# GpSimd's queue issues the spread reads of the neighbour indices

**Profile.** How to read it: one execution, slowest core, us unless ns; L and a number is a source line. 1 busy time by engine, 2 the same in 40 slices (tenths; PEclk the granted TensorE clock), 3 DMA queues, 4 the chain that set the end, 5 groups by cost and what they waited for, 6 DMA issues and landing times.

```text
span 1647.4 us, 39221 instructions
## 1 busy us (share of the span) xinstructions
PE 1475.5 (90%) x13854; PEld 694.2 (42%) x13854; DVE 1150.8 (70%) x3432; ACT 950.8 (58%) x1958; POOL 708.2 (43%) x741
## 2 busy tenths in 40 slices
PE   6999799999989988888889889898989898889985
PEld 2444445555544433344344434444444444444432
DVE  3222123333326988888888988898989888888996
ACT  0010256666646766666666666666666666666763
POOL 2000245656535545444444444444454444444432
PEclk9999679999978999999999999999999999999998
DMA  8777324444424444444444444444444444444443
GB/s 135 150 144 135 80 60 109 105 107 110 104 68 113 101 118 117 117 118 117 117 117 126 123 119 123 115 125 114 124 117 119 118 124 117 122 118 117 122 109 83
DMA packets 232483, 188.49 MB, mean 114 GB/s; under 512 B 177536, under 2 KB 204416, under 8 KB 232320
## 3 DMA queue, kind: packets, MB, share of 16 engines
q1 hardware_dynamic: 232320, 186.34, 47.0%
HBM read 155.74 MB, written 30.51 MB: 113 GB/s over the span
## 4 chain that ended last, share of the span: by engine, by line
DMA 32%; PE 31%; SPq 19%; DVE 13%; issue 3%; POOL 1%; ACT 0%; ACTq 0%; POOLq 0%
DMA idx_d<-idx 25%; PE bank L808 10%; SPq L302 8%; DMA idxb<-idx_d 6%; SPq L295 4%; PE bank L848 4%; PE bank L831 4%; DVE top L733 4%; PE bank L856 3%; PE bank L840 3%; SPq L287 3%; PE bank L863 3%; DVE idx L720 3%; DVE onehot L726 2%; DVE t L715 2%
## 5 line engine op out<-in xcount | busy, mean ns | idle before, releaser
L505 ACT ACTIVATE gel<-bank 112x512 f32<-112x512 f32 x784 | 406.1, 601 | 240.6 <-PE bank L994 240.3
L733 DVE TENSOR_REDUCE top<-gel 112x256 f32<-112x2048 f32 x196 | 444.4, 2267 | 0.9 <-ACT gel L505 0.9
L994 PE MATMUL bank<-onehot,pb 64*48 64x512 bf16 x4704 | 313.9, 402 | 97.9 <-DVE onehot L726 97.6
L384 POOL TENSOR_TENSOR rest<-pf,pb 128x192 f32<-128x192 f32 x196 | 133.2, 680 | 576.4 <-ACT pf L498 576.4
L355 POOL TENSOR_TENSOR rs<-ve,mhalf 112x16 f32<-112x16 f32 x56 | 162.5, 2901 | 294.0 <-DVE ve L643 294.0
L994 PEld LDWEIGHTS bank<-onehot,pb 64*48 64x48 bf16 x4704 | 125.3, 103 | 349.7 <-issue 261.4
L981 PE MATMUL bank<-yb,wq 25*48 25x512 f32 x3136 | 246.1, 606 | 3.8 <-ACT gel L505 3.8
L726 DVE TENSOR_SCALAR onehot<-idxb,par 128x2048 bf16<-128x2048 uint16 x196 | 153.7, 784 | 116.0 <-DMA idxb<-idx_d 115.3
L808 PE MATMUL bank<-xrows,toep 120*120 120x448 f32 x384 | 161.5, 582 | 13.4 <-DVE xrows L576 13.4
L720 DVE FIND_INDEX8 idx<-t,bank 128x8 uint16<-128x64 f32 x784 | 160.7, 223 | 0.0
L656 DVE TENSOR_TENSOR hn<-bank,hcs 128x448 f32<-128x448 f32 x56 | 35.0, 625 | 177.5 <-PE bank L848 177.5
(11 more groups left out here) (83 smaller groups left out, 1944.1 us busy)
## 6 DMA issues: line engine op xcount, KB each, us to landing
idxb<-idx_d SPq DMA_DIRECT2D x392, 256.0 KB, 3.9
xrows<-in_x SPq DMA_DIRECT2D x24, 392.0 KB
xrows<-conv_d SPq DMA_DIRECT2D x112, 84.0 KB
xt<-in_x SPq DMA_DIRECT2D x112, 84.0 KB
x_d<-x1o SPq DMA_DIRECT2D x112, 84.0 KB
ht<-x_d SPq DMA_DIRECT2D x112, 84.0 KB
xt<-x_d SPq DMA_DIRECT2D x56, 168.0 KB, 3.3
out<-x1o SPq DMA_DIRECT2D x112, 84.0 KB
```

What stands on the lines that cost most here:

```text
L384: nc.gpsimd.tensor_tensor(rest[:, :], pf[:, m % 2, :], part[:, 0, :], ALU.subtract).then_inc(s["rest_done"], 1)
L505: nc.scalar.activation(gel[:, k, t, :, :].rearrange("p i k -> p (i k)"), bank[0:GR, EB[t], :], ACT.Gelu).then_inc(s["gel_done"], 1)
L733: nc.vector.tensor_reduce(top[:, k, :, :], gel[:, k, :, :, :], axis=mybir.AxisListType.X, op=ALU.max).then_inc(s["top_done"], 1)
L994: last = mm(bank[64 * h:64 * h + O, EB[g], :], pb[64 * u:64 * u + NN, n % 3, part, g, :], onehot[64 * u:64 * u + NN, k, :, g, :], start=Fa ...
```

**Old kernel.**

| what | value |
|---|---|
| time, median of 3 runs | 1663.3 us (1644.9 to 1664.66) |
| the profiled execution | 1649.22 us, span 1647.4 us |
| busy share of the span | PE 90%, DVE 70%, ACT 58%, POOL 43% |
| 1200 to 1500 us: busy | PE 269.62, DVE 267.88, ACT 199.51, POOL 139.43 us; PE clock 0.95 |
| the chain that ended last, by engine | DMA 32%, PE 31%, SPq 19%, DVE 13% |
| the same, by line | idx_d<-idx 25%, SPq L302 8%, idxb<-idx_d 6%, SPq L295 4% |
| spread reads issued from 700 to 1600 us | 312, two for each unit; 3.9 us from issue to landing |
| VectorE's MAX8 (L715), FIND_INDEX8 (L720) | 215 ns, 223 ns each, four of each for a unit |

**Task.**

```python
y = affine(conv1x1(x, fc1_w, fc1_b), fc1_s, fc1_t)
nodes = window_partition(y, 8).reshape(Bw, C, 64).transpose(0, 2, 1)
idx = knn_idx(nodes, 9)                      # top_k of -distance
x_j = vmap(lambda n, i: n[i])(nodes, idx)
feat = concatenate([x_i, x_j - x_i], -1)
h = gelu((einsum('bnkc,oc->bnko', feat, ew) + eb) * es + et)
h = max(h, axis=2)
y = affine(conv1x1(window_reverse(h), fc2_w, fc2_b), fc2_s, fc2_t) + x
```

**Patch.** The function that both wrote and read back the indices is divided. SyncE only writes them to HBM (`send_idx`), without waiting for them to land. GpSimd waits for the landing and issues the two spread reads of unit n + 4 at the start of its slot n, ahead of `split(n + 2)`. GpSimd's slots begin at -4 and not at -2. The semaphore of the writes becomes four, used in turn. The transfers, their sizes and the buffers stay the same.

```diff
-        idx_out = sem("idx_out")
+        idx_out = [sem(f"idx_out{i}") for i in range(AHEAD)]
...
-            def pass_idx(m):
-
-                k, r = m % NX, m % (2 * WX)
+            def send_idx(m):
+
                 sp.wait_ge(s["idx_done"], G * (m + 1))
                 for p in range(2):
...
-                                 ).then_inc(idx_out, 16)
-                sp.wait_ge(idx_out, 32 * (m + 1))
-                for h in range(2):
-                    half = idx_d[r, h, :, :, :]
-                    spread = bass.AP(tensor=half.tensor, offset=half.offset, ap=[[0, NN], [1, NN * G * NB]])
-                    sp.dma_start(idxb[NN * h:NN * h + NN, k, :, :, :].rearrange("p i s k -> p (i s k)"), spread
-                                 ).then_inc(idx_in[k], 16)
-
+                                 ).then_inc(idx_out[m % AHEAD], 16)
...
                 if n + AHEAD < NU:
-                    pass_idx(n + AHEAD)
+                    send_idx(n + AHEAD)
...
+            def spread_idx(m):
+
+                pool.wait_ge(idx_out[m % AHEAD], 32 * (m // AHEAD + 1))
+                for h in range(2):
+                    half = idx_d[m % (2 * WX), h, :, :, :]
+                    spread = bass.AP(tensor=half.tensor, offset=half.offset, ap=[[0, NN], [1, NN * G * NB]])
+                    nc.gpsimd.dma_start(idxb[NN * h:NN * h + NN, m % NX, :, :, :].rearrange("p i s k -> p (i s k)"), spread
+                                 ).then_inc(idx_in[m % NX], 16)
...
             def pool_slot(n):
                 i, wx = divmod(n, WX)
+                if n + AHEAD < NU:
+                    spread_idx(n + AHEAD)
                 if 0 <= n + 2 < NU:
                     split(n + 2)
...
-            for n in range(-2, NU):
+            for n in range(-AHEAD, NU):
                 pool_slot(n)
```

More of the change, by code:

```diff
@@ L288, in store_iter @@
                                      ).then_inc(final_out[b], 16)
-            def pass_idx(m):
-                k, r = m % NX, m % (2 * WX)
+            def send_idx(m):
                 sp.wait_ge(s["idx_done"], G * (m + 1))
                 for p in range(2):
-                    sp.dma_start(idx_d[r, :, :, p, :].rearrange("u i e -> i u e"),
-                                 idx[NN * p:NN * p + NN, k, :, :].rearrange("p (u t) e -> p u (t e)", u=2)
-                                 ).then_inc(idx_out, 16)
-                sp.wait_ge(idx_out, 32 * (m + 1))
-                for h in range(2):
-                    half = idx_d[r, h, :, :, :]
-                    spread = bass.AP(tensor=half.tensor, offset=half.offset, ap=[[0, NN], [1, NN * G * NB]])
-                    sp.dma_start(idxb[NN * h:NN * h + NN, k, :, :, :].rearrange("p i s k -> p (i s k)"), spread
-                                 ).then_inc(idx_in[k], 16)
+                    sp.dma_start(idx_d[m % (2 * WX), :, :, p, :].rearrange("u i e -> i u e"),
+                                 idx[NN * p:NN * p + NN, m % NX, :, :].rearrange("p (u t) e -> p u (t e)", u=2)
+                                 ).then_inc(idx_out[m % AHEAD], 16)
             for b in range(2):
@@ L323, in sp_slot @@
                 if n + AHEAD < NU:
-                    pass_idx(n + AHEAD)
+                    send_idx(n + AHEAD)
             load_iter(2, 0)
             for n in range(AHEAD):
-                pass_idx(n)
+                send_idx(n)
             for n in range(NU):
```

**Forecast.** The prediction took a new loop through GpSimd's wait and split to bound the graph stage: 6.35 us a unit instead of 5.77, over 196 units 114 us more, so 1775 us, between 1675 and 1870 us.

**After the run.** New time over old: 1.2481, so slower.

The kernel after takes 2066.66 us (median of 10 runs, 2046.29 to 2095.44), beside 1654.35 us for the kernel before. The ratio is 1.2481, with a 95% interval of 1.24 to 1.2562: 25% slower, 412 us, 2.1 us for each of the 196 units. The medians are over all runs, some of which took 1.5% or more longer than the fastest of their kernel, and the ratio is over the fast ones alone.

The account below looks back on a forecast made before the run.

Parts of the forecast that it names:

- SyncE's queue bounded the graph stage: Graph stage: SyncE's wait of 3.75 us, reads of 1.13 us, and strip transfers explain 5.77 us against VectorE's 5.15 a unit.
- the wait ahead of the split makes a new ring: GpSimd's slot: waiting for unit n + 4's index before splitting n + 2 leads through gather and distances to n + 6's search.
- The size of that ring: From one index search to the next but one: 11.9 to 13.8 us for two units, 5.95 to 6.9 us a unit.
- SyncE's price of the issues: GpSimd's two spread-read issues cost 1.1 us as on SyncE, giving 11.9 us for two units.
- a guessed one: GpSimd's two spread-read issues cost an estimated 2 to 3 us, giving 12.8 to 13.8 us for two units.
- the 3.8 of the sum: From the end of unit n + 4's index search until its writes have landed: 3.8 us.
- The step that failed: the power operation: GpSimd, once in seven units: 4.8 us between a split and the next spread read, delaying it some 2 us, 0.3 a unit.
- a shorter step on TensorE: Where no norm is turned, gather to distances is half a microsecond shorter, giving back most of the power operation's 0.3 us.
- 114 us had been allowed for everything: Whole kernel: 196 units at 6.35 instead of 5.77 us make it 114 us slower.
- The prediction's other case: Split never holds up the gather; VectorE bounds the stage at 5.15 to 5.3 us a unit, about 1550 us; over 2% faster: 0.12.

Follow-up runs that it names:

- only the power operation late: The kernel after, but GpSimd's slot runs the split ahead of the spread reads, with the power operation still behind them: 1760.69 us in one run.

**Why the prediction was right about the side and wrong about the size.**

The change took the wait for the written indices and the spread reads off SyncE and put them at the head of GpSimd's slot. The kernel went from 1654 to 2067 us; 1775 us had been predicted, with a range of 1675 to 1870 us.

**The main cause.** GpSimd now waits for the indices of unit n + 4 to land in HBM before it does anything else in its slot. Behind that wait stand two pieces of work that others wait for: the split of unit n + 2, which the gather needs, and once in seven units a power operation of 4.8 us, which VectorE needs before its next index search. Both wait for an index search and then hold up a later one, so each is a closed ring. With the same reads still issued by GpSimd, but at the end of its slot and with the power operation at its head, the kernel took 1611 us, 455 us less. With nothing moved at all, and only the wait added to GpSimd in the kernel before, it took 1942 us. The order is the cause, and the queue that issues is a smaller part.

**That SyncE's queue bounded the graph stage: right as to the side, but little was to be won.** The prediction set 5.15 us of VectorE's work against units of 5.77 us and held that SyncE's serial wait and issues made up the difference. The queue's share of the chain did fall from 19% to 3%. The kernel of 1611 us, in which GpSimd does not give the gain back, is some 2% faster than the one before (ratio 0.9789, interval 0.9716 to 0.9861). Its strips take 38.9 us, 5.6 us a unit, and not 5.15 to 5.3: TensorE is as full there (272.49 of 300 us) as VectorE (273.66), as it was before (269.62 beside 267.88), and the prediction had counted VectorE alone.

**That the wait ahead of the split makes a new ring: right.** With the power operation moved to the head, so that the ring through the split was alone, the kernel took 1841 us. That is 181 us or 0.92 us a unit above the kernel before, 6.7 us a unit.

**The size of that ring: somewhat too small, with terms wrong both ways.** The prediction put a lap of two units at 11.9 us with SyncE's price of the issues, 12.8 to 13.8 us with a guessed one, and took 6.35 us a unit. With the power operation moved to the head, two units took 13.4 us on average, inside that sum, but the terms were others. One lap in the trace after took 15.3 us: 2.8 us to the reads, 1.1 us of issues, 4.3 us of split, 2.8 us of gather, 2.7 us to the end of the distances, 1.6 us of search. The issues cost what they had cost SyncE (0.549 us each); no run shows the 2 to 3 us for both that had been guessed. The landing took 1.0 us less than the 3.8 of the sum. Both errors went the other way. Missing were 2.0 us in the split, one operation of which took 3.23 us instead of 0.55, and 2.4 us on TensorE, whose granted clock was 0.53 around this gather. Missing too was the landing of 6.0 us in one unit of seven, whose writes SyncE issues behind the output stores. A ring that makes TensorE wait seems to pay twice: over the whole kernel the gather's matmuls went from 402 to 461 ns each, at a mean clock of 0.865 instead of 0.948.

**The step that failed: the power operation.** The prediction saw it only as 4.8 us of GpSimd's time that delays the next reads by some 2 us, 0.3 us a unit, and let a shorter step on TensorE cancel most of that. It did not follow the result to who waits for it. VectorE spreads that result in the very next slot, ahead of its next index search. So between two searches there now lie the landing, the issues, a split and the whole power operation. From 1000 us on, this interval took 12.9 us after (18 strips), 8.7 us before (14 strips, in which VectorE waited for the spread reads there and not for the power operation), and 6.2 us with the power operation moved to the head of the slot (16 strips). Moving the power operation ahead of the wait gave 225 us (2067 to 1841), 1.15 us a unit, against the 0.3 allowed. Of the 292 us between the prediction and the measurement, this one term makes at least (1.15 - 0.3) x 196 = 167 us. The ring alone, at 181 us where 114 had been allowed for everything, makes another 67.

**The same oversight came back in an experiment.** With only the reads moved to the end, 1555 to 1620 us were expected and 1711 measured. The reads at the end of one slot are still ahead of the power operation of the next; VectorE waited 5.5 us a strip for it. Of the orders tried only both moves together brought the kernel below the one before.

**How the terms add up.** The four orders make a table: both late 2067 us, only the split late 1841 us, only the power operation late 1761 us, neither 1611 us. The sum of the two alone, 230 + 150 = 380 us, is less than the 455 us of both, though 1841 and 1761 us are one run each. That a power operation behind a late split comes later still would fit.

The prediction's other case, in which the waits overlap and VectorE bounds the stage at 1550 us, did not come about in this order of the slot; 1611 us is the nearest that a run came to it.

**What to carry to other kernels.**

Before a wait is moved to another engine's queue, list everything that stands behind it in that queue, the rare long operation too, and for each find who waits for its result and what that waiter does next. If the way leads back to the thing waited for, it is a ring, and its lap, divided by the units in flight, is the new period. A wait for something two units ahead belongs at the end of the slot, behind all work that the present units need, and a rare long operation at the head of its slot, or the wait of the slot before still holds it up (1711 us here with the first move alone, 1611 us with both); and an engine taken off the chain gains nothing until the engine that took over its waits is seen to have room for them in that order.

**What the runs showed of the hardware.**

**An elementwise operation of GpSimd can take 3 us instead of 0.55, depending on which VectorE operation comes next.** In the kernel after, from 1000 to 1700 us, 29 operations of the split began during VectorE's neighbour reduce (L737), over 0.6 us before its end, with the one-hot operation (L730) next in VectorE's queue and following without a gap. 26 of them took over 2 us, ending 0.5 to 0.7 us after the one-hot operation. When the next operation was the final addition (L753), it was none of 10. In the run that added only the wait (1000 to 1510 us) it was 10 of 12 and none of 32, so GpSimd's own DMA issues are not needed for it. In the kernel of 1611 us (1000 to 1500 us) it was 33 of 36 and none of 25, so these long operations alone do not make a kernel slow. In the kernel before, from 1000 to 1700 us, 6 began so, and all were short. The Trainium skill, page "SBUF — State Buffer", section "SBUF: two separate sides", says that VectorE and GpSimd share a pair of ports by an exclusive lock, held for a whole instruction by whichever started first, where VectorE's instruction runs in a two-port mode or reads two inputs from SBUF. The stretched operations, which end only after the one-hot operation has, agree that one engine keeps the other out entirely, if the one-hot operation is such an instruction. Where they differ is the start: the one-hot operation takes 0.75 us, yet in the lap shown GpSimd's operation had begun 1.7 us before it, during the reduce, and did not end until 0.7 us behind it. That the one-hot operation claims the ports as soon as its input has landed, ahead of its turn, would fit, but it was not tried.

**A DMA issue cost GpSimd what it cost SyncE.** Two reads of 256 KB took 1.06 to 1.11 us of its queue, with SyncE 1.13 us in the kernel before, and the median from issue to landing was 3.9 us from either. The page "DMA: Bandwidth & Descriptors" of the Trainium skill, section "Issuing engines are not separate DMA queues", has it that a second issuing engine saves only sequencer time; the equal landing agrees.
